# A four-layer conditioned block: layer 3's context products placed in layer 1's top-k stage, with their weights loaded in three parts, and a new merged order

**Trace summary.** One profiled execution on the slowest core, in us unless ns is written; L12 is line 12 of the kernel. 1 busy time (PEld: TensorE's weight loads), 2 busy tenths in 40 slices (PEclk: granted clock), 3 DMA queues, 4 the chain that ended last, 5 costly groups with the idle time before them and its releaser, 6 DMA issues.

```text
span 297.4 us, 6426 instructions; the slowest of 8 cores (290.2 to 297.4 us)
## 1 busy us (share of the span) xinstructions
PE 264.2 (89%) x2356; PEld 214.4 (72%) x2356; DVE 182.0 (61%) x705; ACT 162.4 (55%) x638; POOL 49.2 (17%) x82
## 2 busy tenths in 40 slices
PE   3999998889699887967889999899989999998993
PEld 2875666657599766846688898656777598897992
DVE  0468789598623667799964536676867823513414
ACT  1426758277354498457658131598867255553520
POOL 4231000000212102055443103000110220000000
PEclk9999999999889999999779999999999999999998
DMA  6999982009995690000000003995000000000001
GB/s 159 272 301 344 346 281 74 3 5 251 312 309 188 212 338 18 2 1 4 0 0 3 1 2 106 317 313 203 0 3 2 1 2 2 0 0 2 0 0 37
DMA packets 5111, 32.84 MB, mean 110 GB/s; under 512 B 1403, under 2 KB 3032, under 8 KB 3800
## 3 DMA queue, kind: packets, MB, share of 16 engines
q1 hardware_dynamic: 4792, 31.90, 33.5%
q10 hardware_dynamic: 288, 0.53, 0.8%
HBM read 32.16 MB, written 0.27 MB: 109 GB/s over the span
## 4 chain that ended last, share of the span: by engine, by line
PE 36%; DVE 7%; ACT 4%; issue 2%; POOL 2%; DVEq 0%; ACTq 0%; POOLq 0%
PE bank L584 21%; PE bank L719 4%; PE bank L846 3%; PE bank L828 2%; PE bank L740 2%; PE bank L871 2%; ACT probs L982 1%; PE bank L662 1%; DVE nmax L1250 1%; POOL rstd L536 1%; DVE xh L1099 1%; DVE left L1282 1%; PE bank L821 1%; PE bank L696 0%; DVE KM L1180 0%
## 5 line engine op out<-in xcount | busy, mean ns | idle before, releaser
L982 ACT ACTIVATE probs<-bank,nmax 128x77 f32<-128x77 f32 (+2 forms) x192 | 68.8, 396 | 26.2 <-DVE nmax L1248 12.5
L584 PE MATMUL bank<-hT,w_odd 128*128 128x128 f32 x288 | 38.8, 277 | 1.1 <-ACT hT L891 1.0
L846 PE MATMUL bank<-ident,probs 128*128 128x128 f32 (+1 forms) x256 | 36.2, 278 | 3.8 <-ACT probs L982 1.6
L846 PEld LDWEIGHTS bank<-ident,probs 128*128 128x128 f32 (+1 forms) x256 | 28.3, 143 | 15.2 <-ACT probs L982 5.1
L536 POOL TENSOR_TENSOR rstd<-ve,mhalf 128x1 f32<-128x1 f32 (+1 forms) x21 | 11.6, 551 | 156.7 <-DVE ve L1066 156.7
L584 PEld LDWEIGHTS bank<-hT,w_odd 128*128 128x128 f32 x288 | 35.1, 191 | 2.6 <-ACT hT L891 1.5
L982 ACT ACTIVATION_READ_ACCUMULATOR probs<-bank,nmax 128x1 f32 x160 | 35.5, 222 | 0.0
L789 PE MATMUL bank<-ident 128*128 128x128 f32 x192 | 31.4, 304 | 2.1 <-POOL ident L517 1.5
L789 PEld LDWEIGHTS bank<-ident 128*128 128x128 f32 x192 | 27.6, 212 | 5.7 <-issue 2.5
L584 PE MATMUL bank<-hT,w_even 128*128 128x128 f32 x224 | 28.5, 280 | 0.6 <-issue 0.6
L584 PEld LDWEIGHTS bank<-hT,w_even 128*128 128x128 f32 x224 | 27.1, 196 | 1.8 <-issue 0.8
(11 more groups left out here) (187 smaller groups left out, 481.2 us busy)
## 6 DMA issues: line engine op xcount, KB each, us to landing
w_odd<-in_w3a SPq DMA_DIRECT2D x1, 6144.0 KB, 23.1
w_even<-in_w SPq DMA_DIRECT2D x1, 4096.0 KB, 15.4
w_odd<-in_w SPq DMA_DIRECT2D x1, 3072.0 KB, 23.2
w_odd<-in_ada SPq DMA_DIRECT2D x1, 2304.0 KB, 20.2
w_more<-in_w3b SPq DMA_DIRECT2D x1, 2057.0 KB, 28.3
w_even<-in_w SPq DMA_DIRECT2D x1, 2048.0 KB, 30.2
w_odd<-in_w SPq DMA_DIRECT2D x1, 2048.0 KB, 13.1
w_more<-in_ada SPq DMA_DIRECT2D x1, 1792.0 KB, 10.3
```

What stands on the lines that cost most here:

```text
L584: last = nc.tensor.matmul(dst, x, y, start=(n == 0), stop=(n == len(pairs) - 1))
L846: last = nc.tensor.transpose(b_[0:keys, at:at + P], probs[:, score_slot(scores), src:src + keys], ident[:, :])
L982: last = nc.scalar.activation(probs[:, r, x * width:(x + 1) * width], score_bank(t)[:, x * width:(x + 1) * width], ACT.Exp, bias=nmax[:, r ...
```

**Old kernel.**

| | before |
|---|---|
| time, median of 3 runs | 299.13 us (298.66 to 300.44) |
| the profiled execution's own time | 299.16 us |
| its span (slowest core, core 3) | 297.4 us |
| busy in the span: PE, DVE, ACT, POOL | 264.2, 182.0, 162.4, 49.2 us |
| chain that ended last: PE, DVE, ACT, issue | 36%, 7%, 4%, 2% |
| core 0: span, mean granted TensorE clock | 290.2 us, 1.000 |
| core 3: span, mean granted TensorE clock | 297.4 us, 0.979 |
| load of layer 2's weights (`w_even`, 4,096 KB), issue to landing | 15.4 us |
| load of layer 3's first weights (`w_odd`, 6,144 KB) | 23.1 us |

**Computes.**

```python
# layer 1, cross-attention
scores = einsum('bqhd,bkhd->bhqk', q, k) / sqrt(D)
top_s, top_i = jax.lax.top_k(scores, 16)
attn = softmax(top_s); vg = take_along_axis(v, top_i)
o = einsum('bhqk,bhqkd->bqhd', attn, vg) @ w_co + b_co
...
# layer 3; prototype_bank is the context (77 tokens), global_anchor the condition
nx = layer_norm(x, ln_gamma, ln_beta)
q = nx @ Wq; k = prototype_bank @ Wk; v = prototype_bank @ Wv
weights = softmax(einsum('bth,bph->btp', q, k) * H ** -0.5)
evidence = einsum('btp,bph->bth', weights, v)
combined = concatenate([nx, evidence, anchor], axis=-1)
router_probs = softmax(combined @ router_W + router_b)
h = silu(einsum('btc,ecr->bter', combined, e_w1) + e_b1)      # 3 experts
routed = sum((einsum('bter,erh->bteh', h, e_w2) + e_b2) * router_probs[..., None], axis=-2)
g = sigmoid(silu(combined @ gate_w1 + gate_b1) @ gate_w2 + gate_b2)
return x + g * (routed @ out_w + out_b)
```

**Modification.** The eight context steps of layer 3 move ahead of layer 2's `KC` and `VC`, and the merged order puts them among layer 1's top-k steps. ScalarE empties all their banks, and `G` goes to a new tile, `queried`. Layer 3's weights come in three parts: those on the context into `w_even` once layer 0 is through (before layer 2's weights, which now wait for the last `AV`), those on the tokens into `w_odd` once layer 1 is through, Wq into `w_more`. What `AV` makes has a place of its own at the end of `w_odd`. The whole order is a new one, in layers 0 to 3.

```diff
-W3_A = [("wq", CT, D), ("ck", CT, D), ("cv", CT, D), ("e1", E_N * 6, RH), ("g1", 6, D)]
+W3_EARLY = [("ck", CT, D), ("cv", CT, D), ("e1c", E_N * 4, RH), ("g1c", 4, D)]
+W3_LATE = [("e1", E_N * 2, RH), ("g1", 2, D)]
+W3_MADE = [("e1m", E_N, RH), ("g1m", 1, D)]
+W3_Q = [("wq", CT, D)]
 def owner(t):
+    if t[:2] == (3, "VC"):
+        return "A"                       # and OWNER: WT, G, AV are "A" now
-    for l in (1, 2, 3):
+    for l in (1, 3):
         both += [(l, "KC", 0, 0), (l, "VC", 0, 0)]
     both += [(3, "WT", 0, 0), (3, "G", 0, 0)] + [(3, "AV", m, 0) for m in range(M_N[3])]
+    both += [(2, "KC", 0, 0), (2, "VC", 0, 0)]
-MERGE = ( ...old order... )
+MERGE = ( ...new order... )
@@ sync: loads
             load("w3b", w_more[:, 0:size_of(W3_B)], a["w3b"])
+            load("w3b", w_more[:, size_of(W3_B):size_of(W3_B) + m], a["w3a"][:, 0:m])
             for j in range(HALVES):
                 wait_full(sp, (0, "MO", 0, j))
+            load("w3early", w_even[:, 0:2 * m], a["w3a"][:, m:3 * m])
+            for e in range(E_N):
+                load("w3early", w_even[...], a["w3a"][...])
+            load("w3early", w_even[...], a["w3a"][...])
+            wait_full(sp, (3, "AV", E_N, 0))
             load("w2", w_even[:, 0:size_of(W_LAY[2])], a["w2"])
             for j in range(HALVES):
                 wait_full(sp, (1, "MO", 0, j))
-            load("w3a", w_odd[:, 0:size_of(W3_A)], a["w3a"])
+            for e in range(E_N):
+                load("w3late", w_odd[:, 2 * RH * e:2 * RH * (e + 1)], a["w3a"][...])
+            load("w3late", w_odd[...], a["w3a"][...])
@@ tensor
                 elif l == 3 and name in ("KC", "WT"):
-                    pe.wait_ge(landed["w3a"], 16)
-                    pe.wait_ge(landed["w3b"], 16)
+                    pe.wait_ge(landed["w3early"], 16 * (E_N + 2))
+                    pe.wait_ge(landed["w3b"], 32)
+                elif (l, name) == (3, "M"):
+                    pe.wait_ge(landed["w3late"], 16 * (E_N + 1))
@@ scalar
+                elif (l, name) == (3, "VC"):
+                    act.wait_ge(tokens_padded, 3)
+                    last = copy_(V3T[:, :, 0:SC], ...)
+                elif name == "WT":
+                    last = copy_(W[3]["wq"]..., b_[:, :])
+                elif name == "G":
+                    last = copy_(queried..., b_[:, 0:CT * SC], scale=SCALE3)
+                elif name == "AV" and n < E_N:
+                    last = copy_(W[3]["e1m"][0:K3, n, :], b_[0:K3, :])
+                elif name == "AV":
+                    copy_(W[3]["g1m"][0:K3, 0, :], b_[0:K3, 0:D])
+                    last = copy_(W[3]["r"][0:K3, 4, :], b_[0:K3, D:D + E_N])
                 elif name == "KC":
+                    if l == 2:
+                        wait_full(act, (3, "G", 0, 0))
@@ vector: the same five copies are gone
```

More of the change, by code:

```diff
@@ L82 @@
 ADA_SIZE = [m * CT * D for m in ADA_M]
-W_EVEN = max(size_of(W_LAY[0]), size_of(W_LAY[2]))
-W_ODD = max(size_of(W_LAY[1]), size_of(W3_A), ADA_SIZE[1] + ADA_SIZE[2])
-W_MORE = max(ADA_SIZE[0], size_of(W3_B))
+W_EVEN = max(size_of(W_LAY[0]), size_of(W_LAY[2]), size_of(W3_EARLY))
+W_ODD = max(size_of(W_LAY[1]) + size_of(W3_MADE), ADA_SIZE[1] + ADA_SIZE[2])
+W_MORE = max(ADA_SIZE[0], size_of(W3_B) + size_of(W3_Q))
 NSELF = [SELF_GROUPS[l] for l in range(3)]
@@ L129 @@
 OWNER = {"CX": "A", "AR": "V", "AT": "V", "GR": "V", "T0": "A", "T1": "A", "T2": "A", "KP": "A", "QP": "A", "V": "V", "KC": "A", "VC": "V", "DS": "A", "O": "V",
-         "QC": "A", "M": "A", "MO": "V", "WT": "V", "G": "V", "AV": "V", "S": "A", "PT": "A", "RL": "V", "E": "V", "GO": "V", "RR": "A", "OUT": "V"}
+         "QC": "A", "M": "A", "MO": "V", "WT": "A", "G": "A", "AV": "A", "S": "A", "PT": "A", "RL": "V", "E": "V", "GO": "V", "RR": "A", "OUT": "V"}
 AD_SETS = [[(0, 0)], [(0, 1), (0, 2), (1, 0), (1, 1)], [(1, 2), (2, 0), (2, 2)]]
@@ L195 @@
 MERGE = (
[L196 to L200, removed]
+    "606071670017070617160667106700006010210672101207172127611203016607302111423134150710317333010060510611001006071102102112"
+    "211170340103317070317050011001111010001011170001010001107612010212102041011100307777060317033077771057808877181878027102"
+    "177116681608812881689692609041909109613003709670919937090931051101110117007011101111617010011100000700172022010112670202"
+    "331010242011430011031130135301030150100110012127100121011214103130031310705011101100010010100111000000011001100101101111"
+    "1111111010"
 )
@@ L228, in order @@
     return {t: k + 1 for k, t in enumerate(x for x in SEQ if x[1] in names)}
-NORM, SPREAD, HEADS, KEYS, QUERIES, CONTEXT, UNITS, SCORED, TURNED, SUMMED = (order(n) for n in ("norm", "sp", "ho", "KM", "QR", "KC", "su", "sc", "tn", "sv"))
+NORM, SPREAD, HEADS, KEYS, QUERIES, UNITS, SCORED, TURNED, SUMMED = (order(n) for n in ("norm", "sp", "ho", "KM", "QR", "su", "sc", "tn", "sv"))
 SCORES, TURNS = list(SCORED), list(TURNED)
@@ L236 @@
 SUM_OF = {(l, g, j): SUMMED[l, "sv", n, j] for l, _, n, j in SUMMED for g in summed_groups(l, n)}
+CONTEXT = {t: k + 1 for k, t in enumerate(t for t in SEQ if t[1] == "KC" and t[0] < 3)}
 CHOSEN = {t: k + 1 for k, t in enumerate(t for t in SCORES if is_top_k(t[0], t[2]))}
@@ L299, in build @@
         kcT = sb("kcT", [P, CT, SC])
+        queried = sb("queried", [P, CT, SC])
         ident = sb("ident", [P, P])
@@ L342, in build @@
         po = [bank[7][:, j * D:(j + 1) * D] for j in range(HALVES)]
-        LOAD_NAMES = ("cond", "vec", "ada0", "x", "keys0", "qv0", "const", "heads", "mask", "ctx", "kv0", "attn0", "mlp0", "ada0b", "gbias", "ada1", "ada2", "rows", "rows3", "w1", "mlp1", "w2", "w3a", "w3b")
+        LOAD_NAMES = ("cond", "vec", "ada0", "x", "keys0", "qv0", "const", "heads", "mask", "ctx", "kv0", "attn0", "mlp0", "ada0b", "gbias", "ada1", "ada2", "rows", "rows3", "w1", "mlp1", "w2", "w3early", "w3late", "w3b")
         landed = {n: sem(f"landed_{n}") for n in LOAD_NAMES}
@@ L395, in lay @@
             return got
-        W = [lay(w_even, W_LAY[0]), lay(w_odd, W_LAY[1]), lay(w_even, W_LAY[2]), {**lay(w_odd, W3_A), **lay(w_more, W3_B)}]
+        W = [lay(w_even, W_LAY[0]), lay(w_odd, W_LAY[1]), lay(w_even, W_LAY[2]), {**lay(w_even, W3_EARLY), **lay(w_odd, W3_LATE), **lay(w_odd, W3_MADE, size_of(W_LAY[1])), **lay(w_more, W3_B + W3_Q)}]
         for l in (1, 2):
@@ L494, in _ @@
             load("w3b", w_more[:, 0:size_of(W3_B)], a["w3b"])
+            e1_at, g1_at = 3 * m, 3 * m + E_N * 6 * RH
+            load("w3b", w_more[:, size_of(W3_B):size_of(W3_B) + m], a["w3a"][:, 0:m])
             for j in range(HALVES):
                 wait_full(sp, (0, "MO", 0, j))
+            load("w3early", w_even[:, 0:2 * m], a["w3a"][:, m:3 * m])
+            for e in range(E_N):
+                load("w3early", w_even[:, 2 * m + 4 * RH * e:2 * m + 4 * RH * (e + 1)], a["w3a"][:, e1_at + RH * (6 * e + 2):e1_at + RH * (6 * e + 6)])
+            load("w3early", w_even[:, 2 * m + 4 * RH * E_N:size_of(W3_EARLY)], a["w3a"][:, g1_at + 2 * D:g1_at + 6 * D])
+            wait_full(sp, (3, "AV", E_N, 0))
             load("w2", w_even[:, 0:size_of(W_LAY[2])], a["w2"])
@@ L499, in _ @@
                 wait_full(sp, (1, "MO", 0, j))
-            load("w3a", w_odd[:, 0:size_of(W3_A)], a["w3a"])
+            for e in range(E_N):
+                load("w3late", w_odd[:, 2 * RH * e:2 * RH * (e + 1)], a["w3a"][:, e1_at + RH * 6 * e:e1_at + RH * (6 * e + 2)])
+            load("w3late", w_odd[:, 2 * RH * E_N:size_of(W3_LATE)], a["w3a"][:, g1_at:g1_at + 2 * D])
             for j in range(HALVES):
@@ L676, in use @@
                     if l == 3:
-                        pe.wait_ge(context_ready, CONTEXT[2, "KC", 0, 0])
+                        pe.wait_ge(context_ready, CONTEXT[1, "KC", 0, 0])
                     src = ctxnT if l == 2 else ctxT
@@ L734, in use @@
                     b_ = free_bank(t)
-                    products = [(b_[:, :], 6 * n + 2, w["e1"])] if n < E_N else [(b_[:, 0:D], 2, w["g1"]), (b_[:, D:D + E_N], 2, w["r"])]
+                    products = [(b_[:, :], 4 * n, w["e1c"])] if n < E_N else [(b_[:, 0:D], 0, w["g1c"]), (b_[:, D:D + E_N], 2, w["r"])]
                     for dst, first, rows in products:
@@ L744, in use @@
                     b_ = free_bank(t)
-                    last = mm(b_[:, 0:SC], [(x(k), kcT[:, k, :]) for k in range(CT)])
+                    last = mm(b_[:, 0:SC], [(x(k), queried[:, k, :]) for k in range(CT)])
                 elif name == "PT":
@@ L759, in use @@
                     b_ = free_bank(t)
-                    first, rows, tiles = (6 * n, w["e1"], 4) if n < E_N else (0, w["g1"], CT)
+                    first, rows, made, at_made, tiles = (2 * n, w["e1"], w["e1m"], n, 4) if n < E_N else (0, w["g1"], w["g1m"], 0, CT)
                     for c in range(tiles):
                         at = slice(c * P, (c + 1) * P)
-                        last = mm(b_[:, at], [(rows[:, first + k, at], x(k)) for k in range(CT)] + [(rows[0:K3, first + 4, at], attended[:, j, :])])
```

(17 more changed lines are left out.)

**Effect.** Faster: a run takes 0.65% less time than it did.

| | before | after |
|---|---|---|
| time, median of 20 runs | 299.23 us | 297.26 us |
| ratio to before, 95% interval | | 0.9935, 0.9915 to 0.9955 |
| profiled execution: own time, span of the slowest core | 299.16, 297.4 us | 296.51, 294.6 us |
| span of the slowest core, mean; its granted clock | 297.6 us, 0.981 | 295.4 us, 0.991 |
| mean granted clock of all cores | 0.987 | 0.993 |

The kernel became 0.65% faster, about 2 us, where 5 us were forecast. Some executions had the cores of one die disturbed; ratios and means leave these out. Per-core means of the kernel before are from its runs beside the experiments.

A forecast was written before the change was run, and what follows sets the result against it. The prediction took TensorE to bound the context products' old place in layer 2, and VectorE the top-k stage. It summed 299.1 - 9.7 + 2.5 + 3 - 1 to about 294, predicting 294.0 us, range 289.5 to 299.0.

The forecast's parts named there:

- 9.7 us of TensorE time leave layer 2, and all but 2.5 us comes back: Layer 2: moving out AV steps (6.6 us) and keys, values and G (3.1 us) saves 9.7 us, less 2.5 us of waits.
- The top-k stage grows by 3 us: Layer 1's top-k stage: scores reach VectorE later behind moved products and ScalarE gets the copies, charged at 3 us.
- The clock gives about 1 us: Top-k stage: fuller TensorE work may raise the granted clock there, which could give 1 us.
- The loads fit: Layer 2's weights, starting near 157 us, would land near 173, before layer 2 begins at about 181.
- the way to 303 us: Late last AV and layer 2 weights, delayed exponentials, top-k stage over 10 us longer; slower by over 1% had chance 0.09.

**Why the forecast went wrong.**

A gain of 5 us was forecast and 2 us came. The main cause: the change as a whole shortened nothing at full clock, and the 2 us gained are the granted clock. From layer 1's second norm to the last norm ahead of layer 2 the kernel got 3.2 us longer, and 3.0 us shorter behind it. Cores that kept 0.999 or more took 291.95 us before and 292.2 after. The slowest core went from 297.6 us at 0.981 to 295.4 us at 0.991, and the mean over all cores from 0.987 to 0.993. Point by point:

- **9.7 us of TensorE time leave layer 2, and all but 2.5 us comes back.** This step failed. Everything from the last norm ahead of layer 2 on shortened by only 3.0 us at full clock, 111.7 to 108.65, where 7.2 us were forecast. Two terms were off. TensorE's busy time there fell by 5.3 us, not 9.7, for other work came the other way; layer 2's own value products of the context, 1.0 us, are one part that the forecast forgot, and the others are not told apart here. And far more than 2.5 us of waits opened. With the old order kept and only the context steps moved, 7.1 us less TensorE time gave back 0.3 us, so 6.8 us of it had covered waits. The other 2.7 us of the gain behind layer 1 came with the new order, in which steps stand otherwise over these waits. But there too one stretch of 11.95 us that TensorE filled to 11.95 had 1.85 us less work after the change and stayed 11.94 us long, with two waits of 0.95 and 0.90 us in it. A busy share of 100% was read as "each microsecond taken out comes back". It only says that the order had placed enough work over the waits.
- **The top-k stage grows by 3 us, from products ahead of the scores and from copies on ScalarE.** The size was right, 3.2 us, which is partly luck, for the mechanism was mostly not. With the same order but for one statistics step and one norm, each put past another step, the stage took 66.5 us instead of 68.3, with all products and copies in place. With most of the products left out it did not get shorter: the second of its two stretches with moved products took 18.33 us with and without them, at full clock; the first took 18.08 us with them and 18.71 without, but there at a clock of 0.73. More than half of the growth came from the new order, in which VectorE twice stands for GpSimd's 0.57 us step, 1.4 us of waiting in all. About 1.3 us appeared with the move alone in the old order; which step of it costs them was not tried. TensorE work can lengthen this stage where it stands badly: 8.8 us of idle products, added in the old order with nothing moved, made it 2.4 us longer.
- **The clock gives about 1 us.** Right in kind, too small. In the kernel before a core at 0.98 took 296.2 us, one at 0.99 took 293.9 and one at full clock 291.95, so 0.01 of granted clock is worth about 2.1 us. The slowest core gained 0.0097, which is 2.0 us of the 2.2 us that its span fell. The moved work alone did not bring this: with the old order kept and only the context steps moved, the mean clock was 0.987, as before; on the slowest core a dip in layer 2 took the place of one in the top-k stage. And one of the two dips that the slowest core lost with the change, at 74 to 89 us, lay ahead of all that was moved. Nor does the busy share of a stretch say by itself whether the clock falls. Two cores of the kernel before, with TensorE busy 15.68 and 15.56 of 20 us from 130 to 150 us, were granted 1.00 and 0.88; two cores of the changed kernel, busy 13.05 us each of the 15 us behind that, 0.89 and 1.00. What leaving work out does is plain all the same: with most of the moved products left out of the changed kernel, all eight cores were granted 0.56 to 0.73 over 19 us of the top-k stage. The Trainium skill, "TensorE: Matmul & The Clock Gate", Part 1, says of the gate that "the default state is throttled, and activity releases the throttle". By that rule, less work in a stretch can mean more time, and the runs agree: with the products left out in layer 2 the kernel took 0.7% longer.
- **The loads fit.** They did. Layer 2's weights, 4,096 KB, were asked for at 153.1 us, once the last context product was through, landed in 15.3 us, and no TensorE wait in the trace ends with them. So the way to 303 us, with late weights and a stage more than 10 us longer, did not come.

The clock's share was tested in the other direction too. With nothing moved and 8.8 us of idle products added to the top-k stage, the mean granted clock rose to 0.995, cores at full clock got 3.9 us slower, and the time stayed the same (ratio 1.0001, 0.9969 to 1.0032). The clock paid for the longer stage. What remains open is why one core of a run loses clock and another does not, at the same work: the profiled run of the kernel before had one core at 1.000 and one at 0.979.

**What to carry to other kernels.**

Before moving work off an engine that looks full, ask what the rest of the stretch waits for without it: in this kernel, work that filled the time between a residual and its norm gave next to nothing back when it left, and the gain had to come from a new order of what stayed. Where the granted clock differs between cores, compare cores at equal clock first, because a change of 2 us in the time may be no change in the schedule at all. When a step's operand is made by another engine, keep one unrelated step of the bounding engine between the request and the use: two such places gave 1.8 us here.

**What the runs showed of the hardware.**

Leaving out TensorE work of layer 2 made the kernel 0.7% slower; the granted clock fell from 1.00 to 0.89 and 0.87 in stretches of 16 and 14 us. With such work left out of the top-k stage of the changed kernel, the clock fell to between 0.56 and 0.73 over 19 us, on all eight cores, and the time was not told apart from that with the work.

What a lowered clock costs depends on where it falls. In the kernel before, each hundredth of mean granted clock cost a core about 2.1 us of 292. With the products left out of the top-k stage, where VectorE sets the length, the cores had 0.970 and took 294.5 us in the mean, 2.3 us more than the changed kernel's cores at full clock: 0.8 us for each hundredth.

The granted clock differs between cores that run the same program on the same amount of work: 0.89 and 1.00 over 15 us in which TensorE was busy 13.05 us on both.
